# A macaron block on eight cores: values made before the attention, fp32 scores, halves in separate steps, new orders

### What is the reference?

```python
def ffn(x):                                # weights are +1 or -1, from booleans
    h = concatenate([x, -x], -1)
    h = relu(s0 * (h @ w(k0))) * 2         # 256 -> 512
    h = relu(s1 * (h @ w(k1))) * 2         # 512 -> 512
    return s2 * (h @ w(k2))                # 512 -> 128

def attn(x):
    q, k, v = x @ Wq.T + bq, x @ Wk.T + bk, x @ Wv.T + bv
    qk = q @ k.T
    theta = 0.5 + 0.2*sigmoid(qk) + 0.15*tanh(qk) + 0.1*relu(qk)
    return softmax(theta) @ v @ Wo.T + bo

x = x + 0.5 * ffn(layernorm(x))            # x: (4, 1024, 128) fp32
x = x + attn(layernorm(x))
x = x + 0.5 * ffn(layernorm(x))
```

### What does the change do?

- The value weights are applied first: `values` multiplies each transposed key tile by `w_val`, and `attend` uses the result, so that the transpose and projection of the joined output, `both_t` and the bias row go. The output bias is added to `w_val` by a second matmul.
- Keys, queries and the folded query weights are plain fp32, one fp32 matmul for a score tile in place of three fp32r ones; their low halves go.
- `layer_0`, `layer_1` and `layer_2` take a `part`, so that the high and the low half are separate steps.
- Pairs 0 and 1 have their mean subtracted by VectorE (`centre`) and their sign applied with the copy out of PSUM, and use the raw weights.
- k1 and k2 are read with four rows to a partition; the weights are rearranged as they are made; ScalarE, VectorE and GpSimd each make a part of w1.
- Normalising pairs 2 and 3 moves from VectorE to ScalarE. The warming matmuls, 30 ahead of all, become 13, 14, 6 and 3 between the first steps.
- Banks and the orders on all engines are new.

```diff
-            sp.dma_start(k1_u8[:], k1.rearrange("(t p) f -> p t f", p=P)).then_inc(k1_in, 16)
+            sp.dma_start(k1_u8[:], k1.rearrange("(p t) f -> p t f", p=P)).then_inc(k1_in, 16)
...
             def x_high(g):
                 act.wait_ge(*x_ps[g])
-                nc.scalar.activation(x_t[:, slot(g), HI, :], bank[X_BANK[g]][:, 0:PAIR], ACT.Copy).then_inc(x_hi.sem, 1)
+                if g < 2:
+                    act.wait_ge(*signs_done[0])
+                nc.scalar.activation(x_t[:, slot(g), HI, :], bank[X_BANK[g]][:, 0:PAIR], ACT.Copy,
+                                     scale=sign_both[:, 0:1] if g < 2 else 1.0).then_inc(x_hi.sem, 1)
...
+            def values_out(g):
+                act.wait_ge(*value_ps[g])
+                n = tiles(g)
+                nc.scalar.activation(v_ones[:, n.start:n.stop, 0:D], bank[VALUE_BANK[g]][:, 0:PAIR].rearrange(
+                    "p (i d) -> p i d", i=2), ACT.Copy).then_inc(value_done.sem, 1)
...
+            def centre(g):
+                dve.wait_ge(*ffn_stats_done[g])
+                for i, j in enumerate(tiles(g)):
+                    last = nc.vector.tensor_scalar(xc[:, j, :], x_sb[:, j, :], ffn_mean_var[:, 2 * g + i, 0:1], None,
+                                                   ALU.subtract)
+                last.then_inc(centred.sem, 1)
...
-            def keys_low(g):
-                cols = slice(g % 2 * PAIR, (g % 2 + 1) * PAIR)
-                dve.wait_ge(*key_hi[g])
-                nc.vector.scalar_tensor_tensor(key_t[:, g // 2, LO, cols], bank[KEY_BANK[g]][:, 0:PAIR], 1.0,
-                                               key_t[:, g // 2, HI, cols].bitcast(F32),
-                                               ALU.add, ALU.subtract).then_inc(key_done.sem, 1)
...
             def attention_out(j):
                 dve.wait_ge(*rden_done[j])
-                dve.wait_ge(*att_out_ps[j])
-                if j == ATTENTION_OUT[0]:
-                    dve.wait_ge(*x_bias_done[0])
-                nc.vector.scalar_tensor_tensor(x_sb[:, j, :], bank[OUT_BANK[j]][:, P:P + D], rden[:, j:j + 1],
-                                               x_sb[:, j, :], ALU.mult, ALU.add).then_inc(x2_done.sem, 1)
+                nc.vector.scalar_tensor_tensor(x_sb[:, j, :], both_out[:, j, 0:D], rden[:, j:j + 1], x_sb[:, j, :],
+                                               ALU.mult, ALU.add).then_inc(x2_done.sem, 1)
...
+            def layer_1(g, p, half, part, free=None):
+
+                take(free)
+                if half == 0:
+                    pe.wait_ge(*w1_first[0])
+                    pe.wait_ge(*w1_second[0])
+                else:
+                    pe.wait_ge(*w1_rest[0])
+                pe.wait_ge(*(h1_hi, h1_lo)[part][g, half])
+                for i in range(2):
+                    for t in (2 * half, 2 * half + 1):
+                        last = nc.tensor.matmul(bank[Z2_BANK[g, p]][:, i * PAIR:(i + 1) * PAIR], w1[:, t, 2 * p + i, :],
+                                                h1[:, slot(g), part, t, :],
+                                                start=(half == 0 and part == HI and i == 0 and t == 0),
+                                                stop=(half == 1 and part == LO and i == 1 and t == T1 - 1))
+                if half == 1 and part == LO:
+                    last.then_inc(z2_ps.sem, 1)
...
+            def values(g, free=None):
+                take(free)
+                pe.wait_ge(*key_done[g])
+                pe.wait_ge(*w_val_done[0])
+                for i in range(2):
+                    cols = slice((g % 2 * 2 + i) * P, (g % 2 * 2 + i + 1) * P)
+                    last = nc.tensor.matmul(bank[VALUE_BANK[g]][:, i * P:(i + 1) * P], key_t[:, g // 2, cols], w_val[:],
+                                            start=True, stop=True)
+                last.then_inc(value_ps.sem, 1)
...
-                split_product(bank[S_BANK[h, j]][:], lambda a: query_t[:, a, j * P:(j + 1) * P],
-                              lambda b: key_t[:, h, b, :]).then_inc(s_ps.sem, 1)
+                nc.tensor.matmul(bank[S_BANK[h, j]][:], query_t[:, j * P:(j + 1) * P], key_t[:, h, :], start=True,
+                                 stop=True).then_inc(s_ps.sem, 1)
...
-            keep_warm(30)
             pe.wait_ge(ident_done, 1)
+            keep_warm(13)
             widen_scales()
-            transpose_x(0)
-            transpose_x(1, free=s_copied[0])
-            average_weights()
-            layer_0(0, 0, free=w0_done[0])
-            layer_0(0, 1, free=x_lo[0])
...
+            keep_warm(14)
+            transpose_x(0, free=s_copied[0])
+            keep_warm(6)
+            transpose_x(1)
+            keep_warm(3)
+            layer_0(0, 1, HI)
+            layer_0(0, 0, HI)
+            layer_0(1, 0, HI, free=x_lo[0])
+            layer_0(1, 1, HI)
+            layer_0(0, 0, LO)
+            average_weights(free=x_lo[1])
```

More of the change, by code:

```diff
@@ L261, in _ @@
             sp.dma_start(b_col[:], b.rearrange("p (i a) -> p i a", a=1)).then_inc(w_in, 16)
[L262 to L268, removed]
+            sp.dma_start(bo_row[:], bo.rearrange("(a d) -> a d", a=1)).then_inc(w_in, 16)
+            sp.dma_start(k2_u8[:], k2.rearrange("(p t) d -> p t d", p=P)).then_inc(k2_in, 16)
+            sp.wait_ge(*res_done[4])
+            sp.dma_start(out_d[:, 0:2, :], x_sb[:, 0:2, :]).then_inc(out_done, 16)
+            sp.wait_ge(last_res_done.sem, 2)
+            sp.dma_start(out_d[:, 2:4, :], x_sb[:, 2:4, :]).then_inc(out_done, 16)
             sp.wait_ge(out_done, 2 * 16)
@@ L460, in _ @@
-            queries_high(1)
+            queries_out(0)
+            w_val_out()
+            queries_out(1)
+            normalise(2)
+            tanh_half(0, 1)
+            tanh_full(0, 1)
             tanh_half(0, 0)
-            keys_high(2)
-            tanh_full(0, 1)
-            keys_high(3)
+            keys(2)
+            normalise(3)
             tanh_full(0, 0)
-            tanh_half(0, 1)
+            values_out(1)
+            keys(3)
+            tanh_half(0, 2)
+            values_out(0)
@@ L753, in _ @@
             residual(0)
+            moments(1)
             moments(0)
-            residual(1)
+            statistics(1)
             statistics(0)
-            moments(1)
-            normalise(0)
-            statistics(1)
-            hidden_2(3, 1)
             hidden_2(2, 0)
@@ L854, in average_weights @@
                 pe.wait_ge(*w0_first[0])
[L855 removed]
+                nc.tensor.matmul(bank[W0_MEAN_BANK][:, 0:F1], averaging[:], w0_raw[:].rearrange("k t p -> k (t p)"), start=True,
                                  stop=True).then_inc(w0_mean.sem, 1)
@@ L859, in transpose_x @@
                 take(free)
-                if g < 4:
-                    pe.wait_ge(x_in[min(g, 2)], 16)
+                if g < 2:
+                    pe.wait_ge(*centred[g])
+                elif g < 4:
+                    pe.wait_ge(x_in[2], 16)
                 else:
@@ L883, in fold_value, with layer_0 @@
                 pe.wait_ge(*wo_done[0])
-                nc.tensor.matmul(bank[W_VAL_BANK][:, 0:D], w_bias[:, 2, :], wo_t[:], start=True, stop=True).then_inc(w_val_ps.sem, 1)
-            def fold_bias(free=None):
+                nc.tensor.matmul(bank[W_VAL_BANK][:, 0:D], w_bias[:, 2, :], wo_t[:], start=True, stop=False)
+                nc.tensor.matmul(bank[W_VAL_BANK][:, 0:D], one_of_d[:], bo_row[:], start=False, stop=True).then_inc(w_val_ps.sem, 1)
+            def layer_0(g, p, part, free=None):
@@ L887, in fold_bias @@
                 take(free)
-                pe.wait_ge(*w_val_done[0])
-                nc.tensor.matmul(bank[OUT_BIAS_BANK][:, 0:D], ones[:], w_val[:], start=True, stop=True).then_inc(out_bias_ps.sem, 1)
-            def layer_0(g, p, free=None):
-                take(free)
-                pe.wait_ge(*w0_done[0])
-                pe.wait_ge(*x_lo[g])
-                for i in range(2):
-                    weights = w0[:, (2 * p + i) * P:(2 * p + i + 1) * P]
-                    for part in (HI, LO):
-                        last = nc.tensor.matmul(bank[Z1_BANK[g, p]][:, i * PAIR:(i + 1) * PAIR], weights,
-                                                x_t[:, slot(g), part, :], start=(part == HI), stop=(part == LO))
-                last.then_inc(z1_ps.sem, 1)
@@ L902, in layer_1 @@
-            def layer_1(g, p, half, free=None):
-                take(free)
-                pe.wait_ge(*(w1_rest[3] if half else w1_first[0]))
-                pe.wait_ge(*h1_lo[g, half])
-                for i in range(2):
-                    cols = slice((2 * p + i) * P, (2 * p + i + 1) * P)
-                    for t in (2 * half, 2 * half + 1):
-                        for part in (HI, LO):
-                            last = nc.tensor.matmul(bank[Z2_BANK[g, p]][:, i * PAIR:(i + 1) * PAIR], w1[:, t, cols],
-                                                    h1[:, slot(g), part, t, :], start=(i == 0 and t == 0 and part == HI),
```

(156 more changed lines are left out.)

623 lines of the change are left out of this document (261 added, 362 removed).

### What did one profiled run look like?

The page is one execution under the profiler, slowest core; times in us unless marked ns, Lnnn a source line. Parts: engine busy times, 40 slices in busy tenths (PEclk is TensorE's granted clock), DMA queues, the critical chain, the costliest instruction groups (busy, mean ns, idle before and its releaser), DMA issues.

```text
span 81.0 us, 1515 instructions; the slowest of 8 cores (77.6 to 81.0 us)
## 1 busy us (share of the span) xinstructions
PE 70.5 (87%) x504; PEld 65.4 (81%) x504; DVE 55.5 (69%) x165; ACT 37.6 (46%) x83; POOL 14.5 (18%) x38
## 2 busy tenths in 40 slices
PE   5995999999999999999939704999999999999960
PEld 5952999999999999996637603999898898899760
DVE  1057357978928169989999995993989672771560
ACT  1421516778160126852394729708866333722400
POOL 4005001985200044004400600000000400050000
PEclk9999999999999999999999999659999999999999
DMA  0887300000000000000000000000000000000011
GB/s 17 233 142 192 65 0 0 0 8 4 0 0 0 0 0 0 8 0 0 0 0 0 0 0 4 0 8 0 0 0 0 4 0 8 0 0 0 0 65 65
DMA packets 2873, 1.67 MB, mean 21 GB/s; under 512 B 818, under 2 KB 2738, under 8 KB 2866
## 3 DMA queue, kind: packets, MB, share of 16 engines
q1 hardware_dynamic: 2592, 1.44, 7.5%
q10 hardware_dynamic: 274, 0.13, 0.5%
HBM read 1.31 MB, written 0.26 MB: 19 GB/s over the span
## 4 chain that ended last, share of the span: by engine, by line
PE 71%; DVE 16%; ACT 4%; issue 4%; ACTq 0%; DVEq 0%
PE bank L911 30%; PE bank L898 9%; PE bank L990 7%; PE bank L923 5%; PE bank L956 5%; PE bank L1006 4%; PE bank L980 3%; DVE terms L680 3%; DVE terms L697 2%; ACT tanh_f L406 2%; DVE terms L691 2%; DVE max_step L686 2%; PE bank L944 1%; PE bank L933 1%; PE bank L866 1%
## 5 line engine op out<-in xcount | busy, mean ns | idle before, releaser
L911 PE MATMUL bank<-h,w 128*128 128x256 f32 x192 | 26.4, 290 | 0.1
L911 PEld LDWEIGHTS bank<-h,w 128*128 128x128 f32 x192 | 24.5, 194 | 0.3 <-DVE h L608 0.3
L371 ACT ACTIVATE h<-bank 128x512 fp32r<-128x512 f32 x12 | 7.2, 598 | 11.1 <-PE bank L911 11.1
L614 DVE SCALAR_TENSOR_TENSOR h<-bank,h 128x512 fp32r<-128x512 f32 x12 | 8.1, 683 | 5.7 <-ACT h L371 5.6
L898 PE MATMUL bank<-x_t,w 128*128 128x256 f32 x48 | 8.8, 335 | 1.0 <-DVE w L540 0.9
L990 PE MATMUL bank<-xn_ones,p_t 128*128 128x130 f32 x64 | 9.5, 300 | 0.1
L608 DVE SCALAR_TENSOR_TENSOR h<-bank,h 128x512 fp32r<-128x512 f32 x12 | 8.1, 681 | 2.1 <-ACT h L366 2.0
L990 PEld LDWEIGHTS bank<-xn_ones,p_t 128*128 128x128 f32 x64 | 9.0, 215 | 0.5 <-ACT p_t L413 0.3
L366 ACT ACTIVATE h<-bank 128x512 fp32r<-128x512 f32 x12 | 6.8, 598 | 4.8 <-PE bank L898 4.8
L898 PEld LDWEIGHTS bank<-x_t,w 128*128 128x128 f32 x48 | 7.7, 235 | 1.6 <-DVE w L540 1.4
L980 PE MATMUL bank<-ident,terms 128*128 128x128 f32 x32 | 5.4, 305 | 3.3 <-ACT tanh_f L406 3.3
(11 more groups left out here) (93 smaller groups left out, 95.8 us busy)
## 6 DMA issues: line engine op xcount, KB each, us to landing
x_sb<-x_dram SPq DMA_DIRECT2D x2, 128.0 KB, 2.5
k_u<-k_dram SPq DMA_DIRECT2D x1, 256.0 KB, 4.6
x_sb<-x_dram SPq DMA_DIRECT2D x1, 256.0 KB, 5.6
w_raw<-w_dram SPq DMA_DIRECT2D x1, 256.0 KB, 5.1
out_dram<-x_sb SPq DMA_DIRECT2D x2, 128.0 KB, 1.9
k_u<-k_dram ACTq DMA_DIRECT2D x1, 128.0 KB, 3.0
bo_wide<-bo_dram SPq DMA_DIRECT2D x1, 64.0 KB, 6.2
k_u<-k_dram SPq DMA_DIRECT2D x1, 64.0 KB, 5.9
```

Source lines behind the costliest of these rows:

```text
L371: nc.scalar.activation(out_ap, z, ACT.Relu).then_inc(h2_hi.sem, 1)
L614: nc.vector.scalar_tensor_tensor(low, z, 0.0, high.bitcast(F32), ALU.max, ALU.subtract).then_inc(h2_lo.sem, 1)
L911: last = nc.tensor.matmul(bank[Z2_BANK[g, p]][:, i * PAIR:(i + 1) * PAIR], w1[:, t, cols], h1[:, slot(g), part, t, :], start=(i == 0 and t ...
```

### What were the times without the change?

| | before |
|---|---|
| median of 3 runs | 82.69 us (82.26 to 83.11) |
| profiled execution | 83.14 us, span of its slowest core 81.0 us |
| cores | 77.6 to 81.0 us, granted clock 0.954 to 0.979 |
| busy in the span | TensorE 70.5 us, weight loads 65.4, VectorE 55.5, ScalarE 37.6, GpSimd 14.5 |
| 30 to 40 us, of 10 us | TensorE 9.87, VectorE 9.17, ScalarE 5.20 |
| 40 to 50 us, of 10 us | TensorE 5.39, VectorE 9.20, ScalarE 6.72 |
| 50 to 60 us, of 10 us | TensorE 9.63 (clock 0.83), VectorE 8.23, ScalarE 6.74 |
| chain that ended last | TensorE 71%, VectorE 16%, ScalarE 4%, issue 4% |

### Did it help?

Run time went down by 7.5%.

The kernel after takes 76.9 us (76.36 to 77.01) against 82.89 us before on the same chip: ratio 0.925, 95% interval 0.9205 to 0.9302. The change is 6.0 us faster; 3.5 us were forecast. A fourth execution of the kernel after took 82.61 us, with the cores of one die at granted clocks of 0.85 to 0.91; it is left out of the range and the ratio.

What follows compares the result with a forecast made beforehand. TensorE was taken to bound the first feed-forward part, with waits through VectorE and ScalarE in the attention. Sum: 82.7 - 1.3 (start) - 2.8 (attention) + 1.1 (TensorE) - 0.5 (shorter way) = 79.2 us, range 76.6 to 82.4.

Steps and rivals of the forecast that it cites:

- VectorE's 4.3 us of steps lie on the path of the attention and give 2.8 us net, 1.7 after TensorE's cost.: Attention, 33 to 50 us: VectorE loses low halves, four normalisations, two weight steps; 2.8 us gained, as ScalarE gets about 2.6.
- The fp32 scores take work off the path wherever they stand.: Attention: VectorE loses low halves of keys (4 x 0.415 us) and queries (2 x 0.40), counted as on the path.
- TensorE pays 1.1 us where it is needed.: Attention: fp32 scores cost TensorE 1.7 us, values 1.9, less 1.5 for output work; about 1.1 of 2 us counts.
- The start gives 1.3 us.: Start-up: fewer warming matmuls, signs some 1.3 us earlier, no wait for mean matmul and centred weights; 1.3 us gained.
- The shorter way to the second feed-forward part gives 0.5 us, its body and end stay.: Between attention and second feed-forward part: a shorter way gains 0.5 us; that part's body and end are unchanged.
- The strongest way to slower, ScalarE as the limit of the attention, about 84.5 us.: Attention: ScalarE's 2.6 us and TensorE's 2 us enter the chain, centring eats the start; about 84.5 us, slower 0.10.

### Why was the prediction right in direction and too small in size?

The main cause of the measured 6.0 us (82.89 to 76.9 us) is the attention, which went from 24.71 to 19.46 us on the slowest core. Before, VectorE was the busiest engine in it (22.02 us) and TensorE idled for 5.0 us; with less work on VectorE, one collision gone, new orders of the steps and a clock that stayed up, TensorE idled for 0.1 us. The second feed-forward part gave 1.56 us, and the start took back 0.75.

What the attention's 5.25 us consist of, each piece measured on its own, in one kernel or the other, so that the sum is a guide and no proof:

- 1.6 us: TensorE's clock. Before, the granted clock was 0.66 from 50 to 55 us on the slowest core, partly at the lower level of 1.2 GHz, right behind a gap in which TensorE idled for 3.26 us; after, TensorE idled 0.1 us in the whole attention and kept 2.4 GHz. Two variants of the kernel before had cores with and without the fall in one execution. With GpSimd's addition of the bias row left out, the attention took 23.82 against 22.24 us; with one addition of VectorE moved forward, 23.41 against 21.77. The Trainium skill, TensorE: Matmul & The Clock Gate, section "What's actually happening", says that the default state is throttled and activity releases it; in the two kernels compared here the clock fell behind the idle stretch and stayed up where there was none, which agrees. Behind shorter gaps, of 1.8 to 2.3 us, it fell on some cores and not on others.
- 0.9 us: a collision between GpSimd and VectorE. GpSimd's addition of the bias row (1.28 us) stretched VectorE's subtraction of one column from 0.15 to 1.08 us. With that addition left out of the kernel before, the attention was 0.9 us shorter on cores whose clock fell as before, and the kernel took 0.973 of the time. The change removes it, since the bias now comes with the value weights. The Trainium skill, GPSIMD Engine Reference, section "1. Specifications", says that GpSimd's SBUF interfaces are shared with VectorE, with contention for VectorE instructions in a two-port mode or with two SBUF inputs; the stretched step has two such inputs, and the trace agrees.
- 1.2 us: the low halves of keys and queries, less what TensorE's longer scores cost. With the three fp32r products and their low halves put back into the new kernel, the attention took 20.7 us and the kernel 78.42 instead of 76.9.
- 0.5 us: normalising on ScalarE. With it back on VectorE in the new kernel, the attention took 19.95 us instead of 19.46.
- About 1.1 us remain (5.25 less the 4.2 above). They belong to the new orders and to the output's projection that is gone; no run tells these two apart.

Built up from the kernel before, in the old orders, the same 5.25 us divide otherwise, and this shows what the orders are worth. Fp32 scores alone made the attention 0.9 us longer (25.6 us). The values made first as well brought it to 22.95 us. The last 3.5 us, to 19.46, came with the new orders and with normalising on ScalarE, of which the latter is 0.5. So with all of the new arithmetic in place, up to 3.0 us hung on the orders; that is a difference of two kernels, and no run changed the orders alone.

The steps of the prediction:

- *VectorE's 4.3 us of steps lie on the path of the attention and give 2.8 us net, 1.7 after TensorE's cost.* The mechanism was right and these terms were about right: in the new order the low halves, net of TensorE's longer scores, were worth 1.5 us of kernel time and normalising 0.4 (1.8 and 0.7 by the ratios). About 1.4 of the 4.3 us stood ahead of the first score, in a stretch where TensorE was busy 25.40 of 25.53 us and which did not shorten. What made the forecast too small is that two causes visible in the profile before were put at nothing: the granted clock falls at 50 to 55 us, and one VectorE step of one column has a mean of 378 ns, with one of four at 1.08 us. They measured 1.6 and 0.9 us. What the new orders give was not priced either.
- *The fp32 scores take work off the path wherever they stand.* The prediction counted this gain without asking for the order. In the old one, with nothing else changed, the kernel took 83.79 against 83.37 us: VectorE's freed time became a wait of 1.42 us for a tanh whose turn on ScalarE came behind the keys.
- *TensorE pays 1.1 us where it is needed.* The price of a matmul was about right (a score tile 0.86 to 0.89 us, at most 0.96 were taken). TensorE had 5.0 us of idle time in the attention of before to put the extra work in. But in the kernel after it is busy 19.33 of 19.46 us and the chain runs through it for the first 10.8 us of the attention, so its work need not be free there. Part of this busy time is waiting, as the same instructions count 19.77 us with normalising back on VectorE. No run changed TensorE's share alone; what this term cost stays open.
- *The start gives 1.3 us.* This step was wrong in sign: the first middle-layer matmul came at 12.44 us instead of 11.69. The scales did come 1.2 us earlier, at 3.08 instead of 4.29 us, but moments, statistics and centring of two pairs hold VectorE for 2.6 us ahead of the raw weights. On top of this comes a second collision with GpSimd, whose conversion of weights now runs beside these steps: it stretched a step of VectorE by 0.7 to 0.9 us on six of eight cores (on the slowest, the subtraction that makes the weights, 1.52 instead of 0.68 us). There the first layer started at 8.42 to 8.62 us; on the two cores where VectorE was spared, at 7.59 and 7.75, as against 7.16 to 7.86 before. The prediction also laid the 3.75 us of the first layer to the low halves. It was TensorE's speed: on four other cores of the same execution the same sixteen matmuls took 2.13 us, and after, they still ran at half speed on seven cores, 0.25 us to a matmul of 256 columns. On cores with the full speed the middle layer began at 9.79 to 9.90 us before and at 9.82 after: the new start gained nothing there.
- *The shorter way to the second feed-forward part gives 0.5 us, its body and end stay.* The stretch lost 1.56 us. Making the values first in the old order, which takes the transposes and projections of the output away, brought it from 18.9 to 18.0 us. The rest goes with the new orders and the separate high and low steps, which no run tells apart.
- *The strongest way to slower, ScalarE as the limit of the attention, about 84.5 us.* It did not come: ScalarE was busy 16.85 of 19.46 us there, less than TensorE and VectorE, though 4.6 us of the chain do run through it. The 84.5 us are also less than the terms named for them, 82.7 + 2.6 + 2.0 = 87.3 us.

Luck had a part in how close the number came. The attention and the second feed-forward part gave 6.8 us where 2.2 net were forecast, and the start lost 0.75 where 1.3 were to be gained: an error of 4.6 us one way and of 2.05 the other. Had the start been right, the time would have been about 74.9 us, below the stated range of 76.6 to 82.4.

### What carries over to other kernels?

In a stretch that one engine paces, look at what that engine waits for and at each of its instructions that takes longer than its twins, before counting the work that a change takes off it: here the waiting, one collision and the clock were about half of the gain in the attention. Work taken off the pacing engine is paid out only if the fixed order of the other engines lets the next tile through; leaving out the same seven steps was worth nothing in the old order and 1.5 us in the new one. Where a change moves work in time, look at what the other engines now do beside it: the earlier centring met GpSimd's conversion and lost 0.8 us. Look at how the cores differ within one execution: the same instructions with and without an event give its price without a further run.

### What did the runs show of the hardware that was not expected?

- The clock does not follow the idle gap alone. With one addition of VectorE moved forward, TensorE's gap in the attention was 1.85 us on core 2 and 1.84 on core 7 of the same execution; core 2 kept 1.00, core 7 had 0.68 from 47 to 51 us. With GpSimd's addition left out, the gap was 2.33 us on core 0, where the clock fell, and 2.31 on core 1, where it did not. And 24 small bf16 matmuls on zeros put into the gap of before kept the clock up on only 13 of 80 cores in ten executions.
- At the start the sixteen matmuls of the first layer took 3.75 us on core 3 of before with a granted clock of 1.00 in the records, 3.63 us on core 4 with 0.53, and 2.14 us on core 6 with 1.00. The record misses some slow stretches, so durations should be read beside it. After, seven of eight cores began the first layer at half speed and have spans of 73.5 to 75.0 us, and one began it at full speed and has 72.0 us; the metric takes the slowest core.
- At the start of the kernel after, GpSimd's conversion of 1024 uint8 columns and VectorE's steps stretch each other. The subtraction of two uint8 inputs on VectorE (512 columns) took 0.68 us alone and 1.52 us on core 3; two centring steps with one tensor input took 0.48 us alone and 1.15 to 1.35 us on five cores. GpSimd's conversion took 1.19 us where it began after both steps (core 3 of the variant with normalising put back), 1.47 us on core 0, where VectorE's subtraction began first, and 1.74 us on core 6, although it is recorded as the first to start there. In each case mainly one of the two pays, about 0.8 us when it is VectorE; the order of the recorded starts does not settle which.
